# One core, a two-layer mixer kernel: the group loop in another order on all engines, banks exchanged, two products moved to GpSimd

## The chip, the cores and the metric

The kernel runs on one core of a Trainium2 chip. Its engines are TensorE (PE; its weight loads are shown apart as PEld), VectorE (DVE), ScalarE (ACT), GpSimd (POOL) and SyncE (SP), which only issues transfers here. Each engine takes its instructions in the order of its own program, and waits on semaphores that the others count up. The metric is the device time of one execution in microseconds (us), lower is better.

## The reference

Two layers, each with a mixer and a feed-forward part. What the loop of interest computes is the second layer's attention-like part and its feed-forward part, beside the first layer's feed-forward part of the tiles ahead:

```python
# first layer: x is the output of a gated scan
z = x @ ternary_quant(W_syn).T + b_syn
thresh = top_k(z, 102)[:, -1:]
hidden = where(z >= thresh, relu(z), 0)
x1 = layernorm(x + hidden @ ternary_quant(W_out).T + b_out)

# second layer, H=16 heads, DK=DV=128, M=64
q, k = rope(hs @ Wq.T), rope(hs @ Wk.T);  v = hs @ Wv.T;  g = hs @ Wg.T
s = clip(hs @ Ws1.T @ Ws2.T + bs2, -32, 32);  z = cumlogsumexp(s)
es, enz = exp(s), exp(-z)
A = tril(q @ k.T) * DK**-0.5
ok = enz * (A @ es);  qv = softmax(ok)
W2 = tril((qv * enz) @ es.T);  o = W2 @ v
o_g = o * rsqrt(mean(o*o) + EPS) * g_norm * (g * sigmoid(g))
out = o_g @ Wo.T      # and a feed-forward part with looked-up weights
```

## The kernel before

The 2 x 1024 positions are 16 tiles of 128. After a prologue (the scan, the weights, the first tiles of the first layer) a loop runs over the tiles i, and in each over four groups g of four heads (`tiles`, `step(i, g)`, `GROUPS`, `GH`). Tiles 0, 14 and 15 and a short end are written out, tiles 1 to 13 are a hardware loop. The same `step` exists once for each engine; the order of the calls in it is the order on that engine, written out by hand. Sequences are carried between tiles by states (`s_qk`, `csum`, `s_v`).

The group loop is a pipeline over three groups. In step g, TensorE does for the group itself: transposes of q and k (L639), the running sum of es (bank 3), transposes of es (L661), the product A (bank 4), the scores (`p_ok`) and the update of the state s_qk (`p_su`, bank 5). For the group before (`prv`, g-1): transposes of pr (L656), W2, o (banks 6 and 7), update of s_v (bank 5, `p_s2`). For the one before that (`prv2`, g-2): transposes of the gated o (L687), output projection (`p_wo`). For the next (`nxt`): projections of q and k (banks 0 and 1), of s, and last of g (bank 4) and v (bank 7). These two last projections are called the g/v projection below.

In between stand the pieces of the first layer: the split of xn into three bf16 parts on GpSimd (`l0_parts`, L1430/L1432, in g=1, for tile i+2), the product z (`l0_z`, banks 7 and 6, in g=1), the transposes of the hidden values (`l0_hT`, L509) and their product (`l0_out`) in g=1. The feed-forward products of the second layer lie in g=0 (down and gate) and g=3 (up).

VectorE does in a step: A with the mask (L1325), W2 with the mask (L1329), enz (L1336), the rope of the next group (L1278, L1279), s_qk (L1346), ox and its minimum (L1350, L1352), s_v (L1362), the clamp of s (L1367), the reciprocal of the softmax's sums (L1380), pr times it (L1385), the gate (1+tanh)*g (L1392), the scaled o (L1396). Between them lie the 25 steps that find the 102 largest of 1024 (MAX8, L1025, and MATCH_REPLACE8, L1022), dealt out by `TOP_OF` and the calls `some(n)`; those that are left stand at a step's end.

ScalarE copies results out of PSUM (L827), takes the exponentials (L966, L976), the squares of o (L971), v (L979) and the tanh of the gate (L985). GpSimd does the second half of the rope (L1511, L1512), pr = ox*enz (L1519), o*gate (L1526), and the mean and power of the squares (L1531, L1533).

`unit(eng, sem, i, g, nth, per_unit)` makes an engine wait until `sem` has been counted for group g of tile i; `reached` is the same for counts by tile. `N_SOFT` is the count of `v_soft` in a group.

Of the kernel before, what the change touches and what calls it, by code (L numbers as in the profile page):

```python
# [20 lines left out]
ALU = mybir.AluOpType  # L21
# [3 lines left out]
P = 128  # L25
D = 256
# [25 lines left out]
N_SOFT = 4  # L52
# [6 lines left out]
TOP_OF = {2: (0, 7), 3: (7, 17), 0: (17, 23), 1: (23, N_TOP - 1)}  # L59
# [34 lines left out]
def build(nc, a, out):  # L94
    with ExitStack() as ctx:
# [248 lines left out]
        v_og = sem("v_og")  # L344
# [138 lines left out]
        def _(pe):  # L483
# [148 lines left out]
            def step(i, g):  # L632
# [16 lines left out]
                if prv:  # L649

                    unit(pe, v_soft, i, g - 1, N_SOFT, N_SOFT)
# [23 lines left out]
                if now:  # L675

                    unit(pe, v_sg, i, g)
# [3 lines left out]
                if prv2:  # L681

                    unit(pe, v_og, i, g - 2)
                    if now:
                        unit(pe, c_cs, i, g)
                    for h in range(GH):
                        ins = pe.transpose(bank[:, 3, h * P:(h + 1) * P], o_gated[:, o_slot(h) * P:(o_slot(h) + 1) * P], ident[:])  # L687
                    ins.then_inc(p_ogT, 1)
# [39 lines left out]
                if now:  # L728

                    unit(pe, v_a, i, g)  # L730
                    unit(pe, v_su, i, g - GROUPS)
                    for h in range(GH):
                        s = (GH * g + h) * M
                        mm(bank[:, 4, h * M:(h + 1) * M], am[:, h * P:(h + 1) * P], es[:, g % 2, h * M:(h + 1) * M], True, False)
                        ins = mm(bank[:, 4, h * M:(h + 1) * M], qkT[:, h * P:(h + 1) * P], s_qk[:, s:s + M], False, True)
                    ins.then_inc(p_ok, 1)

                    unit(pe, c_esT, i, g)
                    unit(pe, v_w2, i, g - 1)
# [861 lines left out]
```

## Time and profile before

| | |
|---|---|
| time, median of 3 runs | 1610.49 us (1608.55 to 1610.8) |
| time of the profiled execution | 1608.64 us |
| its span, first to last instruction | 1606.8 us |
| TensorE busy | 1464.2 us, 91% |
| VectorE busy | 1349.3 us, 84% |
| ScalarE busy | 575.3 us, 36% |
| GpSimd busy | 547.0 us, 34% |

Busy time is the time in which an engine runs an instruction that computes or moves data. Waits are put down to the instruction that released them. A row of the order of time gives the start, the duration, the engine, the line of the kernel, the operation and, in brackets, how long the engine stood idle before it and what released it. All the matmuls go through one helper, L485, so they are told apart by the names of what they write and read (ScalarE's copies likewise: L827).

### The profile page before, as it was taken

To read this page: it belongs to the slowest core of one execution; us is meant where nothing else is said; L and a number is where in the kernel's file an instruction comes from. 1 tells how busy PE (TensorE), PEld (TensorE's weight loads), DVE (VectorE), ACT (ScalarE), POOL (GpSimd) and SP (SyncE) were. 2 spreads that over 40 slices of the span, in tenths; PEclk is the share of its full clock that TensorE was granted. 3 is DMA by queue.
4 is the path that set the end of the run, shared out by engine and by line. 5 is a ranking of instruction groups with operands and counts; after the bars stand their busy time and mean duration, and the time that the engine had idled before them with its cause. 6 is when DMAs were issued, how large, how long until landed. Compare 5 with 4: busy or idle time off the path is not lost.

```text
span 1606.8 us, 29357 instructions
## 1 busy us (share of the span) xinstructions
PE 1464.2 (91%) x9996; PEld 1042.4 (65%) x9996; DVE 1349.3 (84%) x1991; ACT 575.3 (36%) x1852; POOL 547.0 (34%) x621
## 2 busy tenths in 40 slices
PE   4776699999999999999999999999999999999997
PEld 2333367677677676766776766767667767677775
DVE  8999878889897979888898989798888979797553
ACT  2046333333333333333333332333333333323342
POOL 2103333333334233433333342334333343423231
PEclk9999799999999999999999999999999999999998
DMA  8050000000000000000000000000000000000000
GB/s 315 30 183 4 7 1 8 5 8 0 10 0 10 0 3 7 3 7 3 7 0 10 0 10 0 3 7 3 7 3 7 0 10 0 7 0 4 1 4 4
DMA packets 20303, 27.68 MB, mean 17 GB/s; under 512 B 2277, under 2 KB 18329, under 8 KB 19242
## 3 DMA queue, kind: packets, MB, share of 16 engines
q1 hardware_dynamic: 20266, 27.20, 5.0%
q8 instruction: 22, 0.36, 0.1%
q14 instruction: 15, 0.12, 0.0%
HBM read 23.00 MB, written 4.19 MB: 17 GB/s over the span
## 4 chain that ended last, share of the span: by engine, by line
PE 42%; DVE 33%; issue 16%; ACT 4%; POOL 3%; DVEq 1%; DMA 0%; POOLq 0%; ACTq 0%; SPq 0%
PE bank L485 38%; DVE zbuf L1022 8%; DVE top L1025 5%; DVE arena L1279 2%; DVE arena L1336 2%; DVE zbuf L1033 1%; DVE arena L1396 1%; POOL arena L1512 1%; DVE arena L1278 1%; DVE arena L1135 1%; DVE arena L1385 1%; ACT arena L827 1%; DVE arena L1329 1%; DVE arena L1320 1%; PE bank L509 1%
## 5 line engine op out<-in xcount | busy, mean ns | idle before, releaser
L827 ACT ACTIVATE arena<-bank 128x512 f32<-128x512 f32 (+2 forms) x400 | 205.8, 555 | 793.6 <-PE bank L485 527.4
L485 PE MATMUL bank<-arena 128*128 128x128 f32 (+3 forms) x3072 | 385.6, 283 | 12.7 <-DVE s_qk L1346 7.1
L485 PE MATMUL bank<-w_f,x_f 128*128 128x512 f16 x1536 | 358.8, 384 | 12.1 <-DVE arena L1313 10.6
L485 PEld LDWEIGHTS bank<-arena 128*128 128x128 f32 (+2 forms) x3072 | 325.0, 182 | 63.1 <-issue 26.1
L1511 POOL TENSOR_TENSOR arena<-arena 128x512 f32<-128x512 f32 x64 | 81.3, 1271 | 760.0 <-DVE arena L1279 549.3
L1025 DVE MAX8 top<-zbuf 128x8 f32<-128x1024 f32 x208 | 254.0, 1221 | 18.2 <-DVE zbuf L1022 10.2
L485 PEld LDWEIGHTS bank<-w_f,x_f 128*128 128x128 f16 x1536 | 143.5, 99 | 192.6 <-issue 20.3
L1022 DVE MATCH_REPLACE8 zbuf<-top,zbuf 128x1024 f32<-128x1024 f32 x192 | 231.6, 1206 | 0.0
L485 PE MATMUL bank<-wo,arena 128*128 128x256 f32 x512 | 127.9, 393 | 3.7 <-ACT arena L827 0.7
L1336 DVE RECIPROCAL arena<-csum 128x256 f32<-128x256 f32 x64 | 111.3, 1740 | 0.0
L485 PEld LDWEIGHTS bank<-wo,arena 128*128 128x128 f32 x512 | 93.3, 192 | 23.4 <-ACT arena L827 13.2
L485 PE MATMUL bank<-s_qk,arena 128*128 128x64 f32 x512 | 99.3, 276 | 0.0
L1526 POOL TENSOR_TENSOR arena<-arena 128x512 f32<-128x512 f32 x64 | 94.2, 1472 | 9.3 <-ACT arena L827 9.3
L966 ACT ACTIVATE arena<-arena,small 128x64 f32<-128x64 f32 x256 | 85.5, 337 | 31.2 <-DVE small L1352 31.1
L1385 DVE TENSOR_TENSOR arena<-arena,small 128x256 f32<-128x256 f32 x64 | 79.9, 1249 | 13.3 <-POOL arena L1519 12.4
L1278 DVE TENSOR_TENSOR arena<-bank,rope_now 128x1024 f32<-128x1024 f32 x64 | 77.4, 1210 | 12.2 <-PE bank L485 9.9
L485 PE MATMUL bank<-x_f,w_lut 128*128 128x128 f16 (+1 forms) x1152 | 73.8, 221 | 12.4 <-ACT arena L827 12.4
L1512 POOL TENSOR_TENSOR arena<-arena 128x512 f32<-128x512 f32 x64 | 82.2, 1285 | 0.0
L485 PEld LDWEIGHTS bank<-x_f,w_lut 128*128 128x128 f16 (+1 forms) x1152 | 65.3, 99 | 24.5 <-ACT arena L827 16.2
L485 PEld LDWEIGHTS bank<-s_qk,arena 128*128 128x128 f32 x512 | 78.1, 193 | 0.0
L1279 DVE TENSOR_TENSOR arena<-bank,rope_now 128x1024 f32<-128x1024 f32 x64 | 77.8, 1215 | 0.0
L971 ACT ACTIVATE arena<-arena 128x128 f32<-128x128 f32 x256 | 75.0, 295 | 0.0
(188 smaller groups left out, 2261.3 us busy)
## 6 DMA issues: line engine op xcount, KB each, us to landing
wo<-in_u SPq DMA_DIRECT2D x4, 512.0 KB, 5.6
x_in<-in_u SPq DMA_DIRECT2D x16, 128.0 KB, 2.0
w_f<-in_wqT SPq DMA_DIRECT2D x2, 1024.0 KB, 6.4
w_f<-in_wvT SPq DMA_DIRECT2D x2, 1024.0 KB, 5.8
xy_scratch<-wo SPq DMA_DIRECT2D x4, 512.0 KB, 10.5
wo<-in_woT SPq DMA_DIRECT2D x1, 2048.0 KB, 8.2
xy_in<-xy_scratch SPq DMA_DIRECT2D x16, 128.0 KB, 2.0
result<-x_in SPq DMA_DIRECT2D x16, 128.0 KB, 1.7
```

Of the source, the lines that this page charges most:

```text
L485: return pe.matmul(o, lhsT, rhs, start=start, stop=stop)
L827: return act.activation(o, i_, ACT.Copy, scale=scale)
L966: act.activation(x, x, ACT.Exp, bias=small[:, 0, h:h + 1], scale=-1.0, accum_out=small[:, 1, h:h + 1]).then_inc(c_soft, 1)
L1022: dve.match_replace(out=zw, in_to_replace=top8[:, r % 2, :], in_values=src, imm_value=LOW).then_inc(z_top, 1)
L1025: dve.max(out=top8[:, r % 2, :], in_=src).then_inc(z_top, 1)
L1278: tt(t1.rearrange("p (h a m) -> p h a m", a=2, m=64), v, cos, ALU.mult).then_inc(v_rope, 1)
L1279: tt(t2.rearrange("p (h a m) -> p h a m", a=2, m=64), v[:, :, ::-1, :], sin, ALU.mult).then_inc(v_rope, 1)
L1336: dve.reciprocal(enz, csum[:, g * 256:(g + 1) * 256]).then_inc(v_enz, 1)
L1385: tt(heads(pr, M), heads(pr, M), over(small[:, 2, :], M), ALU.mult).then_inc(v_soft, 1)
L1511: tt(half(qk, 0), half(t1, 0), half(t2, 0), ALU.subtract).then_inc(g_rope, 1)
L1512: tt(half(qk, 1), half(t1, 1), half(t2, 1), ALU.add).then_inc(g_rope, 1)
L1526: tt(to, o, sg[:, (g - 1) % 2, :].rearrange("p (q b n) -> p b q n", b=2, q=2), ALU.mult).then_inc(g_osg, 1)
```

## The change

- TensorE: in a step, the q/k projection comes right behind W2, and then the transposes of the gated o, the scores, the state product and the output projection. In g=3 the scores and the state product come ahead of the q/k projection, and the output projection follows the transposes. The g projection comes ahead of the v one.
- Banks: g goes to bank 7 and v to bank 4; the state product goes to the upper half of bank 4.
- ScalarE: the squares of o are taken in the following step, behind the copies of pT, esT and csum, into t1 in place of am; o's copy comes behind the exponentials; the tanh comes ahead of the copy of v.
- VectorE: the rope right behind enz (not in g=3), other places for the top-8 steps and another table of them, the reciprocal earlier; L1385 and L1396 are gone.
- GpSimd: pr times the reciprocal and the scaled o are computed here; mean and power of the squares move to the start of the following step, with the scaled o behind them.

```diff
-N_SOFT = 4
+N_SOFT = 3
-TOP_OF = {2: (0, 7), 3: (7, 17), 0: (17, 23), 1: (23, N_TOP - 1)}
+TOP_OF = {2: (0, 6), 3: (6, 14), 0: (14, 22), 1: (22, N_TOP - 1)}
...
 # TensorE
-                    unit(pe, v_soft, i, g - 1, N_SOFT, N_SOFT)
+                    unit(pe, g_pr, i, g - 1, 2, 2)
...
-                    unit(pe, v_sg, i, g)
+                    unit(pe, c_v, i, g)
                     for h in range(GH):
                         ins = mm(bank[:, 4, h * P:(h + 1) * P], qkT[:, 512 + h * P:512 + (h + 1) * P], qkT[:, h * P:(h + 1) * P], True, True)
...
+                if now and g == 3:
+                    scores()
...
+                    project(bank[:, 0, :], 0, n1)
+                    project(bank[:, 1, :], 1, n1).then_inc(p_qk, 1)
+                if prv2:
+                    unit(pe, g_og, i, g - 2)
...
+                        ins = pe.transpose(bank[:, 3, h * P:(h + 1) * P], o_gated[:, o_slot(h) * P:(o_slot(h) + 1) * P], ident[:])
+                    ins.then_inc(p_ogT, 1)
+                if now and g != 3:
+                    scores()
...
                     if now:
-                        unit(pe, c_v, i, g)
+                        unit(pe, v_sg, i, g)
...
-                    if now:
-                        unit(pe, v_su, i, g)
...
+                    project(bank[:, 7, :], 3, n1).then_inc(p_g, 1)
                     if now:
                         unit(pe, v_soft, i, g, 1, N_SOFT)
-                    project(bank[:, 4, :], 3, n1).then_inc(p_g, 1)
-                    project(bank[:, 7, :], 2, n1).then_inc(p_v, 1)
+                        unit(pe, v_su, i, g)
+                    project(bank[:, 4, :], 2, n1).then_inc(p_v, 1)
...
                     if tile2:
-                        unit(pe, c_v, i, g + 1)
+                        unit(pe, v_sg, i, g + 1)
                         l0_z(i + 2)
...
 # ScalarE, behind the copies of qT, kT, pT, esT and csum
+                if prv2:
+                    unit(act, c_o, i, g - 2, 1, 5)
+                    unit(act, g_r, i, g - 3, 1, 2)
+                    for w in range(GH):
+                        act.activation(t1[:, w * P:(w + 1) * P], o_sb[:, w * P:(w + 1) * P], ACT.Square,
+                                       accum_out=small[:, 4, w:w + 1]).then_inc(c_o, 1)
...
+                    unit(act, p_g, i, g + 1)
+                    unit(act, g_osg, i, g - 1)
+                    act.activation(sg[:, (g + 1) % 2, :], bank[:, 7, :], ACT.Tanh, scale=half_unscale).then_inc(c_th, 1)
                     unit(act, p_v, i, g + 1)
                     unit(act, p_s2, i, g - 1)
-                    act.activation(v_sb[:, (g + 1) % 2, :], bank[:, 7, :], ACT.Copy, scale=unscale).then_inc(c_v, 1)
+                    act.activation(v_sb[:, (g + 1) % 2, :], bank[:, 4, :], ACT.Copy, scale=unscale).then_inc(c_v, 1)
...
 # VectorE
-                    tt(heads(pr, M), heads(pr, M), over(small[:, 2, :], M), ALU.mult).then_inc(v_soft, 1)
...
-                    stt(r, r, 1.0, bank[:, 4, :], ALU.add, ALU.mult).then_inc(v_sg, 1)
-                if prv:
-                    unit(dve, g_r, i, g - 1, 2, 2)
-                    unit(dve, g_osg, i, g - 1)
-                    tt(heads(o_gated, P), heads(o_gated, P), over(small[:, 5, :], P), ALU.mult).then_inc(v_og, 1)
+                    stt(r, r, 1.0, bank[:, 7, :], ALU.add, ALU.mult).then_inc(v_sg, 1)
...
 # GpSimd
+                if prv2:
+                    unit(pool, c_o, i, g - 2, 5, 5)
+                    apart(pool)
+                    ts(small[:, 3, :], small[:, 4, :], 1.0 / DK, LN_EPS, ALU.mult, ALU.add).then_inc(g_r, 1)
+                    unit(pool, g_r, i, g - 2, 1, 2)
+                    tt(small[:, 5, :], small[:, 3, :], half_neg[:, 0:GH], ALU.pow).then_inc(g_r, 1)
...
+                    tt(o, o, small[:, 5, :, None].to_broadcast([P, GH, P]), ALU.mult).then_inc(g_og, 1)
...
-                    unit(pool, c_soft, i, g, GH, GH)
+                    unit(pool, v_soft, i, g, 3, N_SOFT)
                     unit(pool, p_pT, i, g - 1)
                     tt(pr, ox, enz, ALU.mult).then_inc(g_pr, 1)
+                    unit(pool, g_pr, i, g, 1, 2)
+                    p = pr.rearrange("p (h m) -> p h m", h=GH)
+                    tt(p, p, small[:, 2, :, None].to_broadcast([P, GH, M]), ALU.mult).then_inc(g_pr, 1)
```

TensorE in group g=2, from the product A on, before. L687 are the transposes of the gated o, `wo` is the output projection, `w_f32,x_f16` with x12 the q/k projection, the 128x64 rows are the scores:

```order
L485 MATMUL bank<-arena 128x128 [waits v_sg,c_qkT]
L485 MATMUL bank<-arena 128x128 x3
L687 MATMUL bank<-ident,arena 128x128 [waits c_cs,v_og]
L687 MATMUL bank<-ident,arena 128x128 x3
L485 MATMUL bank<-arena 128x128 [waits z_sb,c_esT,c_pT]
L485 MATMUL bank<-arena 128x128 x3
L485 MATMUL bank<-wo,arena 128x256 [waits c_ogT]
L485 MATMUL bank<-wo,arena 128x256 x3
L485 MATMUL bank<-w_f32,x_f16 128x512 x12
L485 MATMUL bank<-arena 128x64 [waits v_a]
```

The same place after the change (L736 are the transposes of the gated o):

```order
L485 MATMUL bank<-arena 128x128 [waits c_v,c_qkT]
L485 MATMUL bank<-arena 128x128 x3
L485 MATMUL bank<-arena 128x128 [waits z_sb,c_esT,c_pT]
L485 MATMUL bank<-arena 128x128 x3
L485 MATMUL bank<-w_f32,x_f16 128x512 x12
L736 MATMUL bank<-ident,arena 128x128 [waits c_cs,g_og]
L736 MATMUL bank<-ident,arena 128x128 x3
L485 MATMUL bank<-arena 128x64 [waits v_a]
```

The q/k projection has moved ahead of the transposes of o, which now wait for GpSimd (`g_og`) and not for VectorE (`v_og`); the output projection stands behind the scores.

GpSimd in group g=2, before, from the rope's second half to the power (the three rows in the middle belong to the first layer's norm):

```order
L1511 TENSOR_TENSOR arena<-arena 128x8x64 [waits p_su,v_rope]
L1512 TENSOR_TENSOR arena<-arena 128x8x64
L1452 TENSOR_TENSOR norm<-norm,rows 128x256 [waits z_v]
L1454 TENSOR_TENSOR norm<-norm,rows 128x256 [waits z_g]
L1459 TENSOR_TENSOR x<-norm,xy_in 128x256 [waits l_xy,z_g]
L1519 TENSOR_TENSOR arena<-arena 128x256 [waits p_pT,c_soft]
L1526 TENSOR_TENSOR arena<-arena 128x512 [waits p_ogT,v_sg,c_o]
L1531 TENSOR_SCALAR small<-small 128x4 [waits c_o,v_og]
L1533 TENSOR_TENSOR small<-small,half_neg 128x4 [waits g_r]
```

The same group after the change, from its first row to o*gate:

```order
L1506 TENSOR_SCALAR small<-small 128x4 [waits c_o]
L1508 TENSOR_TENSOR small<-small,half_neg 128x4 [waits g_r]
L1512 TENSOR_TENSOR arena<-arena,small 128x512 [waits g_osg,g_r]
L1443 TENSOR_SCALAR rs<-mv 128x1 [waits z_v]
L1445 TENSOR_TENSOR rs<-rs,half_neg 128x1 [waits z_g]
L1518 TENSOR_TENSOR arena<-arena 128x8x64 [waits p_su,v_rope]
L1519 TENSOR_TENSOR arena<-arena 128x8x64
L1448 TENSOR_TENSOR norm<-norm,rows 128x256 [waits z_v]
L1450 TENSOR_TENSOR norm<-norm,rows 128x256 [waits z_g]
L1455 TENSOR_TENSOR x<-norm,xy_in 128x256 [waits l_xy,z_g]
L1526 TENSOR_TENSOR arena<-arena 128x256 [waits p_pT,v_soft]
L1529 TENSOR_TENSOR arena<-arena,small 128x256 [waits g_pr]
```

Mean, power and the scaled o (L1506, L1508, L1512) stand at the head of the step; pr*enz (L1526) waits for `v_soft` from VectorE where it waited for `c_soft` from ScalarE, and pr*reciprocal (L1529) is new behind it.

VectorE in group g=2 around the reciprocal, before:

```order
L1362 TENSOR_TENSOR s_v<-s_v,bank 128x256 [waits p_s2]
L1367 TENSOR_SCALAR arena<-bank 128x256 [waits p_s2,c_es,p_s]
L1025 MAX top8<-zbuf 128x8 [waits z_top]
L1380 RECIPROCAL small<-small 128x4 [waits c_soft]
L1022 MATCH_REPLACE zbuf<-top8,zbuf 128x1024 [waits v_soft,z_top]
L1385 TENSOR_TENSOR arena<-arena,small 128x256 [waits g_pr]
```

After:

```order
L1020 MATCH_REPLACE zbuf<-top8,zbuf 128x1024 [waits z_top,z_hT]
L1023 MAX top8<-zbuf 128x8 [waits z_top]
L1368 TENSOR_TENSOR s_v<-s_v,bank 128x256 [waits p_s2]
L1373 TENSOR_SCALAR arena<-bank 128x256 [waits p_s2,c_es,p_s]
L1382 RECIPROCAL small<-small 128x4 [waits c_soft]
```

Two top-8 steps now stand ahead of s_v, the reciprocal follows the clamp at once, and it is still behind the wait for `p_s2`.

## Rows read from the trace of the kernel before

**Rows 1.** Busy time in one full tile (columns named in the header).

```profile
core 0: us, PE busy (x) PEld busy (x) DVE busy (x) ACT busy (x) POOL busy (x), PEclk, DMA share, GB/s
815.27:903.76 88.49, 84.64 (x602) 62.06 (x601) 77.88 (x116) 32.03 (x112) 32.34 (x38) 1.00 0.01 4
```

**Rows 2.** TensorE's waits, 300 to 1560 us: total, times, longest.

```profile
PE bank L485 <- ACT arena L827: 20.2, 44, 1.2
PE bank L485 <- DVE x_f L1204: 9.4, 13, 0.7
...
PE bank L485 <- DVE s_qk L1346: 5.0, 14, 0.4
```

**Rows 3.** TensorE in order of time, g=2 (start, us, engine, line).

```profile
855.11 1.16 PE L485 MATMUL bank<-arena 128*128 128x128 f32 x8
856.10 0.60 PE L687 MATMUL bank<-ident,arena 128*128 128x128 f32 x4
856.63 0.71 PE L485 MATMUL bank<-arena 64*128 64x128 f32 x8
857.39 1.99 PE L485 MATMUL bank<-wo,arena 128*128 128x256 f32 x8
...
867.34 2.77 PE L485 MATMUL bank<-w_f,x_f 128*128 128x512 f16 x12
869.94 1.04 PE L639 MATMUL bank<-ident,arena 128*128 128x128 f32 x8
870.81 0.60 PE L485 MATMUL bank<-arena,tri 128*128 128x256 f32 x2
...
873.60 2.29 PE L485 MATMUL bank<-x_f,w_lut 128*128 128x128 f16 x36 [0.81 <-ACT arena L827]
```

**Rows 4.** TensorE in order of time, the ends of g=0, g=1, g=3.

```profile
824.94 2.76 PE L485 MATMUL bank<-w_f,x_f 128*128 128x512 f16 x12
...
830.75 1.13 PE L485 MATMUL bank<-arena 128*128 128x128 f32 x8 [0.33 <-ACT arena L827]
...
842.94 2.77 PE L485 MATMUL bank<-w_f,x_f 128*128 128x512 f16 x12
845.92 1.09 PE L509 MATMUL bank<-ident,zbuf 128*128 128x128 f32 x8 [0.22 <-DVE zbuf L1033]
...
889.73 2.76 PE L485 MATMUL bank<-w_f,x_f 128*128 128x512 f16 x12
...
894.90 3.05 PE L485 MATMUL bank<-w_lut,arena 128*128 128x256 f32 x12 [0.23 <-ACT arena L827]
```

**Rows 5.** VectorE in order of time, g=2.

```profile
867.45 0.42 DVE L1362 TENSOR_TENSOR s_v<-s_v,bank 128x256 f32<-128x256 f32 x1 [1.28 <-PE bank L485]
...
869.26 0.16 DVE L1380 RECIPROCAL small<-small 128x4 f32<-128x4 f32 x1
```

**Rows 6.** GpSimd in order of time.

```profile
829.99 0.40 POOL L1430 CAST x_part<-xnT 128x256 bf16<-128x256 f32 x1
...
833.32 0.40 POOL L1430 CAST x_part<-xnT 128x256 bf16<-128x256 f32 x1 [0.17 <-POOL xnT L1432]
...
844.74 2.26 POOL L1526 TENSOR_TENSOR arena<-arena 128x512 f32<-128x512 f32 x1
...
869.84 0.73 POOL L1519 TENSOR_TENSOR arena<-arena 128x256 f32<-128x256 f32 x1
870.53 1.27 POOL L1526 TENSOR_TENSOR arena<-arena 128x512 f32<-128x512 f32 x1
...
872.21 1.02 POOL L1533 TENSOR_TENSOR small<-small,half_neg 128x4 f32<-128x4 f32 x1
```

**Rows 7.** ScalarE in order of time, end of g=2.

```profile
871.89 0.69 ACT L985 ACTIVATE arena<-bank,scales 128x512 f32<-128x512 f32 x1 [1.06 <-POOL arena L1526]
872.48 1.07 ACT L827 ACTIVATE arena<-bank 128x512 f32<-128x512 f32 x2
```

**Rows 8.** TensorE in order of time, first group of the loop.

```profile
185.54 1.19 PE L485 MATMUL bank<-arena,tri 128*128 128x256 f32 x2 [2.78 <-DVE csum L1259]
```

**Rows 9.** TensorE's waits, 0 to 300 us: total, times, longest.

```profile
PE bank L485 <- DVE arena L1313: 5.0, 2, 4.7
```

More of the change, by code:

```diff
@@ L343, in build @@
         g_r = sem("g_r")
-        v_og = sem("v_og")
+        g_og = sem("g_og")
         p_ogT = sem("p_ogT")
@@ L680, in step @@
                     ins.then_inc(p_a, 1)
-                if prv2:
-                    unit(pe, v_og, i, g - 2)
-                    if now:
[L685 to L688, printed above, removed]
+                if g == 3 and tile1:
+                    unit(pe, c_cs, i, g)
+                    l0_xT(i + 1)
                 if prv:
@@ L918, in step @@
                 now, nxt, prv, prv2, tile1, tile2 = parts(i, g)
-                p1 = (g - 1) % GROUPS
                 if now:
@@ L925, in step @@
                     copy(qkT[:, 512:1024], bank[:, 1, :]).then_inc(c_qkT, 1)
-                    unit(act, p_cs, i, g)
-                    copy(csum[:, g * 256:(g + 1) * 256], bank[:, 3, 0:256]).then_inc(c_cs, 1)
                 if prv:
@@ L967, in step @@
                 if prv:
-                    unit(act, c_o, i, g - 1, 1, 5)
-                    for w in range(GH):
-                        act.activation(am[:, w * P:(w + 1) * P], o_sb[:, w * P:(w + 1) * P], ACT.Square,
-                                       accum_out=small[:, 4, w:w + 1]).then_inc(c_o, 1)
+                    unit(act, p_o, i, g - 1)
+                    unit(act, g_osg, i, g - 2)
+                    unit(act, c_o, i, g - 2, 5, 5)
+                    copy(o_sb, bank[:, 6:8, 0:256]).then_inc(c_o, 1)
                 if nxt:
@@ L1342, in step @@
                     rope(i, g + 1)
+                if nxt and g != 3:
+                    next_rope()
+                    some(1)
                 if now:
@@ L1356, in step @@
                     renew(i + 1, [s_qk[:], csum[:]], reset_qk)
+                if nxt and g == 3:
+                    some(1)
+                    next_rope()
                 if g == 2 and tile1:
                     l0_norm(i + 1, 1)
+                if g >= 0:
+                    some(2)
                 if prv:
@@ L1373, in step @@
                     tt(o_fin[:], x, bank[:, 2, 0:D], ALU.add).then_inc(v_fin, 1)
-                some(1)
+                if now:
+                    unit(dve, c_soft, i, g, GH, GH)
+                    dve.reciprocal(small[:, 2, :], small[:, 1, :]).then_inc(v_soft, 1)
                 if g == 1 and tile1:
@@ L1377, in step @@
                     l0_hidden(i + 1)
[L1378 to L1385 removed]
                 if g == 2 and tile1:
                     l0_norm(i + 1, 2)
[L1388 removed]
+                some(2)
                 if nxt:
```

107 lines of the change are left out of this document (40 added, 67 removed).

## The prediction

> **What bounds the kernel now.** I read the busy time of one full tile first. [rows 1] is such a tile: 88.49 us, TensorE busy for 84.64 of them (96%), VectorE for 77.88 (88%), ScalarE and GpSimd for a third. So TensorE is the bound, VectorE is close behind, and all that reordering can take away is TensorE's idle time. The waits of TensorE between 300 and 1560 us (14.2 tiles) say how much that is: [rows 2] has the three largest, 20.2 us for ScalarE's copies, 9.4 for the low half of x (L1204), 5.0 for the state update (L1346), and all of them together are under 4 us a tile. Then I read the order of time in the group g=2 of that tile, instruction by instruction, since the change is an order. Each piece counts from its start to the start of the next: A takes 0.99 (855.11 to 856.10), the transposes of o 0.53, W2 0.76; the g/v projection 2.6 (867.34 to 869.94), and the q/k one is the same twelve matmuls [rows 3].
>
> The second point to see is the **tail of a group**. Let s be the start of the g/v projection. It is followed by the transposes of q and k, the running sum and the transposes of pr and es, and then TensorE needs ScalarE's copies of qT and kT. In g=0 that takes 824.94 to 830.75 = 5.81 us, in g=2 867.34 to 873.60 = 6.26, in g=3 889.73 to 894.90 = 5.17 [rows 3, 4]. The last one idles for 0.23, so TensorE's own work in a tail is about 4.9 us.
>
> **The change, part by part.**
>
> *Relief of VectorE.* Two products a group leave it (L1385, L1396). They save about 2 us a group of an engine that has 10.6 us of slack in a tile. It pays only where TensorE waits for VectorE. The wait for x (0.72 a tile, 9.4/13) goes, since in g=3 the scores now stand ahead of it and cover it. The wait of the state product for L1346 (5.0/14 = 0.36) goes, since that update moves out of bank 5. **-1.1 a tile.** The wait for the gated hidden values in g=0 stays: without the output projection and the transposes ahead of the q/k projection there is less cover, but the ScalarE copy that stood ahead of the tanh is gone as well. I take +0.1.
>
> *The tail.* The product pr*enz waited for the exponentials alone. Now both products of pr stand on GpSimd and wait for VectorE's reciprocal of the sums, and this stands behind s_v (+= bank 5), which waits for TensorE's last product before s. From s (867.34): s_v starts at 0.11, it and the clamp behind it, 0.42 long each and overlapping at their ends, take 0.67 from start to start, the reciprocal 0.16, so it ends at 0.95 [rows 5]; 0.15 to be seen by GpSimd; pr*enz 0.8 with the wait between the two, pr*reciprocal 0.7 (same size as L1519, 0.73), o*gate 1.27: s+3.9 [rows 6]. The tanh still waits for this product, since it frees its buffer, and it now stands ahead of the copy of v: tanh 0.59, v 0.59, two copies of qT and kT 1.07 and 0.05 to be seen [rows 7]: **s+6.3**, and 0.25 more in g=0, where the copy of xnT stands between. Against the tails of before: 6.5-5.8 = 0.7 in g=0, 0 in g=2 (there three products of the norm were in GpSimd's way already), 6.3-5.2 = 1.1 in g=3. **+1.8 a tile.** In g=1 the products of the feed-forward tile cover it.
>
> *The transposes of o.* They need r, power and scaling, which now all run in the next group: four squares on ScalarE (1.17) behind the copies of qT, kT, pT, esT and the sum, then on GpSimd r and power, which ended 1.43 behind o*gate at 870.53 (1.5 with a wait more), and 1.27 for a product of 128x512 [rows 6]. Let u be the start of A. In g=2 the copies are done at u+1.0, the squares at u+2.2, g_og at u+5.2; TensorE is there after A, W2 and the q/k projection at u+0.99+0.76+2.6 = u+4.35: **+0.9**. In g=1 the five instructions of the split of xn stand ahead on GpSimd. They took 829.99 to 833.72 = 3.73 and start when xnT is copied, at u-0.9 here: r begins at u+2.9, the scaled o is there at u+5.8: **+1.45**. g=0 (down and gate products first) and g=3 (up product and scores first) have 5 us more of cover. The VectorE version of this product stood beside idle time and cost TensorE nothing.
>
> *The output projection in g=3* now follows its transposes at once. Copy and hand-over take what W2 hid before (856.63 to 857.39): **+0.75**.
>
> *The exchanged banks, g=1.* Bank 7 now holds the gate. The product z of the tile after next overwrites it, so z waits for VectorE's product (1+tanh)*g and not for the copy of v. Before, z began when the eight transposes ahead of it (845.92, 1.09 with their overlapping end) were done, s+3.9 with s = 842.94 [rows 4]. Now: o*gate ends at s+4.2 (the last x_in sum stands ahead of the reciprocal and adds 0.33), tanh 0.65, product 0.7 and hand-overs: s+5.8. TensorE is there at s+4.2. **+1.65**, and the later reciprocal adds **0.2** to the wait for the hidden values (0.22 now).
>
> Sum for a tile: 1.8+0.9+1.45+0.75+1.65+0.2+0.1-1.1 = **+5.75 us**. Fourteen tiles (0 to 13) have it all: +80.5. Tile 14 has no split and no z: 5.75-0.55-1.65, and 1.3 more on the copy of hT, which queues behind tanh and v: +4.9. Tile 15 has nothing to cover its four tails (1.2 each), and 0.9 twice and 0.75: +7.3. The table of top-8 steps takes three steps out of the group before the first; TensorE waits there 4.7 us for VectorE [rows 9], so I take -4 of the 3 x 1.3. The drain: -1, since the exponentials come first. Together **+88**: from the profiled execution's 1608.64 (span 1606.8 and 1.8 around it) to **1697 us**. That execution lies 0.1% under the median of the runs, 1610.49, within their scatter. About 0.2% is what a measurement of this kernel can tell from no change.
>
> *A rule against the trace.* The product o*gate took 2.26 us at 844.74, beside VectorE's L1385 and L1033, and 1.27 at 870.53 [rows 6]. The Trainium skill says (SBUF — State Buffer, Who interferes with whom) that a VectorE instruction with two SBUF inputs and a GpSimd instruction that reads SBUF exclude each other for their whole length. The trace agrees here. By that rule L1385 and L1396 can't hold up GpSimd any more, and the new products run beside VectorE instructions that have one SBUF input, but for the one at L1033: the sum keeps 1.27. If the new products met the longer duration in g=1 and g=2 all the same, 1.0 twice a tile would be added, +32 us.
>
> **The rivals.**
> 1. *Faster: the new waits are covered and only VectorE's relief shows.* That is a matter of one place: o*gate must end at s+2.4 instead of s+3.9 in the tail, and the scaled o one microsecond sooner. It would be so if the exponentials, not the last state product, were what the reciprocal waits for, and VectorE's queue had passed s_v by then. For it: VectorE gets 8 us a tile freer, and the q/k projection, and with it the whole chain of the next group, stands 2.4 us earlier. Against: VectorE idled for 1.28 us at s_v for TensorE in g=2 already [rows 5]; freeing it makes it wait longer, not finish earlier. Price: -1.1 and another -0.7 of ScalarE's 20.2 for 16 tiles, -4: **1576 us**.
> 2. *The waits for g_og and for bank 7 are covered, the tail is not* (ScalarE's squares start earlier than I have them, or GpSimd's split is done by then): 5.75 less 0.9, 1.45 and 1.65 is 1.75 a tile, so with ends about **1637 us**.
> 3. *TensorE's clock falls in the new stalls.* After 2.78 us of idling the pair at 185.54 took 1.19 us [rows 8] instead of the 0.60 it takes in the loop (870.81, [rows 3]), twice as long, as at the lower of the clock's two levels. If that lasted for four such pieces it would cost some 1.7 us (my estimate from this pair). After stalls up to 0.97 the loop has a granted clock of 1.00 [rows 1]. The new stalls are 0.9 to 1.65, between the two. Four a tile at 1.7: +109 on top, **1806 us**.
> 4. *No change* (1610): needs the terms to cancel by chance.
>
> **How the numbers follow.** The structure of the waits is read from the code and is firm; what is soft is each term by 0.3 us or so, and whether one wait hides behind another, since TensorE that arrives late at one finds the next one shorter. Forecast 0.66, its own range 1660 to 1735 (4 to 8 us a tile, the upper one with the longer product); rival 1 0.11, rival 2 0.14, rival 3 0.06, no change 0.03. The range from 1635 to 1735 takes in rival 2 and leaves out 0.2. Faster 0.11, same 0.03, slower 0.86.
>
> **What would show it.** After: TensorE's busy time per tile unchanged near 84.6, a tile of 94 us. Waits of TensorE: new rows for GpSimd's scaled o at the transposes of o (about 2.3 a tile) and for VectorE's (1+tanh)*g at z (1.6); the wait for ScalarE's copies up from 1.4 to 3 or more; none for L1204 and L1346's successors. VectorE busy near 70 us a tile, waiting at s_v. In a tail, GpSimd's pr products begin 1.1 us after s. I am wrong if GpSimd finishes the scaled o before the q/k projection ends, or if the tails stay at 5 to 6 us.

## The result, and the profile after

The changed kernel takes **1692.82 us** (median of 4 runs, 1692.03 to 1694.16); the kernel before took 1609.52 beside it (4 runs, 1607.98 to 1610.8). The ratio is 1.0522, with a 95% interval of 1.0509 to 1.0534: 5.2% slower. The prediction was 1697, in a range of 1635 to 1735.

The span after is 1691.1 us. From the page, busy time and share of the span:

```profile
PE 1477.9 (87%) x9996; PEld 1051.1 (62%) x9996; DVE 1248.1 (74%) x1863; ACT 581.5 (34%) x1852; POOL 631.2 (37%) x749
```

VectorE has 101 us less to do (1349.3 before) and GpSimd 84 more, as meant. TensorE does the same 9996 matmuls. Where its time went is seen in stretches that begin with the transposes of the hidden values (L509), which come once in a tile: two neighbouring tiles, and then the fourteen from tile 0 to tile 14. The view is the busy time of windows, with the columns of [rows 1]:

```profile
696.68:789.65 92.97, 84.68 (x600) 62.21 (x600) 70.78 (x105) 32.42 (x112) 37.50 (x47) 1.00 0.01 4
789.65:884.30 94.65, 86.37 (x600) 62.84 (x600) 70.78 (x105) 32.41 (x112) 37.48 (x47) 0.98 0.01 4
228.06:1540.86 1312.80, 1196.70 (x8399) 875.02 (x8398) 992.28 (x1472) 453.44 (x1567) 521.00 (x639) 0.99 0.01 4
```

The same fourteen tiles before:

```profile
226.81:1465.56 1238.75, 1184.84 (x8400) 868.77 (x8398) 1076.31 (x1585) 448.38 (x1568) 449.04 (x528) 1.00 0.01 5
```

The fourteen tiles are 74.1 us longer: 62.2 of it is TensorE idling, 4.4 a tile, and 11.9 is TensorE busy for longer with the same work. The first two tiles above show what that second part is. A tile lasts 92.97 at a granted clock of 1.00, with the busy time of before, or 94.65 at 0.98, with 1.7 more of busy time. Seven of the fourteen are of the long kind.

TensorE's waits from 300 to 1560 us (total, times, longest):

```profile
PE bank L485 <- ACT arena L825: 47.4, 55, 2.9
PE bank L485 <- DVE arena L1392: 28.4, 13, 2.2
PE bank L736 <- POOL arena L1512: 11.4, 27, 0.5
PE bank L656 <- ACT xnT L825: 9.7, 13, 0.8
PE bank L485 <- DVE arena L1312: 8.6, 13, 0.7
PE bank L509 <- DVE zbuf L1031: 7.2, 14, 0.9
```

Against [rows 2], the wait for ScalarE's copies went from 20.2 to 47.4, the waits for bank 7 (L1392) and for the scaled o (L1512) are new, and those for x and for s_qk are gone.

The rows of the order of time that answer to [rows 3] and [rows 4] are these: the tail of g=0, the transposes of o in g=1, the end of g=1 with z, and the transposes and the tail of g=2 and g=3.

```profile
862.08 2.76 PE L485 MATMUL bank<-w_f,x_f 128*128 128x512 f16 x12
...
867.55 0.41 PE L656 MATMUL bank<-ident,arena 128*128 128x128 f32 x2 [0.75 <-ACT xnT L825]
...
868.43 1.80 PE L485 MATMUL bank<-arena 128*128 128x128 f32 x16 [0.26 <-ACT arena L825]
...
873.33 0.66 PE L736 MATMUL bank<-ident,arena 128*128 128x128 f32 x4 [0.40 <-POOL arena L1512]
...
881.08 2.76 PE L485 MATMUL bank<-w_f,x_f 128*128 128x512 f16 x12
884.30 1.09 PE L509 MATMUL bank<-ident,zbuf 128*128 128x128 f32 x8 [0.46 <-DVE zbuf L1031]
887.58 2.76 PE L485 MATMUL bank<-t_syn,x_part 128*128 128x512 bf16 x12 [2.18 <-DVE arena L1392]
...
900.84 0.66 PE L736 MATMUL bank<-ident,arena 128*128 128x128 f32 x4 [0.44 <-POOL arena L1512]
...
908.58 2.76 PE L485 MATMUL bank<-w_f,x_f 128*128 128x512 f16 x12
...
914.67 2.29 PE L485 MATMUL bank<-x_f,w_lut 128*128 128x128 f16 x36 [1.15 <-ACT arena L825]
...
926.27 1.99 PE L485 MATMUL bank<-wo,arena 128*128 128x256 f32 x8 [0.69 <-ACT arena L825]
...
930.94 2.76 PE L485 MATMUL bank<-w_f,x_f 128*128 128x512 f16 x12
...
937.14 3.05 PE L485 MATMUL bank<-w_lut,arena 128*128 128x256 f32 x12 [1.25 <-ACT arena L825]
```

The tails are now 862.08 to 868.43 = 6.35, 908.58 to 914.67 = 6.09 and 930.94 to 937.14 = 6.20, where they were 5.81, 6.26 and 5.17.

One tile earlier, z came behind the same wait and took 1.61 us more:

```profile
792.93 4.37 PE L485 MATMUL bank<-t_syn,x_part 128*128 128x512 bf16 x12 [2.18 <-DVE arena L1392]
```

That is the long kind of tile: the clock is at the lower of its two levels for most of z. The busy time of windows gives a granted clock of 0.61 for these 4.37 us (it is 1.00 for the 2.76 us of z at 887.58):

```profile
792.93:797.30 4.37, 4.37 (x13) 1.94 (x14) 0.00 (x0) 0.64 (x1) 0.00 (x0) 0.61 0.00 0
```

GpSimd at the end of g=1, in order of time, with the chain that z waits for:

```profile
882.44 0.73 POOL L1526 TENSOR_TENSOR arena<-arena 128x256 f32<-128x256 f32 x1 [3.25 <-DVE small L1382]
883.25 1.47 POOL L1529 TENSOR_TENSOR arena<-arena,small 128x256 f32<-128x256 f32 x1
884.68 1.26 POOL L1536 TENSOR_TENSOR arena<-arena 128x512 f32<-128x512 f32 x1
```

And VectorE in the same microseconds:

```profile
882.19 0.17 DVE L1382 RECIPROCAL small<-small 128x4 f32<-128x4 f32 x1
...
882.44 1.81 DVE L1031 SCALAR_TENSOR_TENSOR zbuf<-zbuf,thr 128x1024 f32<-128x1024 f32 x1
886.76 0.69 DVE L1392 SCALAR_TENSOR_TENSOR arena<-arena,bank 128x512 f32<-128x512 f32 x1 [2.51 <-ACT arena L978]
```

The products start 1.36 behind the start of the g/v projection (881.08), because the reciprocal stands behind s_v, the clamp and the sum of x_in. From there the order is fixed: both products, o*gate, the tanh that frees its buffer, (1+tanh)*g, and only then bank 7 is free for z.

### The profile page after: what moved, and what is told of

Read it like the earlier page. It is cut to its first block, busy times and chain, and to the rows that moved or that the text cites. A ratio compares the mean times of both kernels' runs of the same rounds, so it can differ in the third digit from the quotient of the medians.

```text
span 1691.1 us, 29248 instructions
## 1 busy us (share of the span) xinstructions
PE 1477.9 (87%) x9996; PEld 1051.1 (62%) x9996; DVE 1248.1 (74%) x1863; ACT 581.5 (34%) x1852; POOL 631.2 (37%) x749
## 4 chain that ended last, share of the span: by engine, by line
PE 33%; issue 23%; DVE 21%; POOL 15%; ACT 6%; POOLq 1%; DVEq 1%; DMA 1%; ACTq 0%; SPq 0%
PE bank L485 30%; POOL arena L1536 5%; DVE arena L1278 4%; POOL arena L1519 4%; DVE zbuf L1020 3%; POOL arena L1526 3%; DVE top L1023 3%; DVE arena L1334 2%; ACT arena L825 2%; DVE arena L1323 2%; DVE arena L1277 1%; ACT arena L978 1%; DVE arena L1133 1%; POOL arena L1518 1%; ACT arena L949 1%
## 5 line engine op out<-in xcount | busy, mean ns | idle before, releaser
L485 PE MATMUL bank<-arena 128*128 128x128 f32 (+3 forms) x3072 | 394.0, 283 | 10.4 <-ACT arena L825 7.3
L485 PEld LDWEIGHTS bank<-arena 128*128 128x128 f32 (+2 forms) x3072 | 331.3, 182 | 56.3 <-issue 25.7
L825 ACT ACTIVATE arena<-bank 128x512 f32<-128x512 f32 (+2 forms) x400 | 199.7, 551 | 409.3 <-PE bank L736 230.5
L1518 POOL TENSOR_TENSOR arena<-arena 128x512 f32<-128x512 f32 x64 | 81.4, 1273 | 385.9 <-PE bank L485 239.9
L1506 POOL TENSOR_SCALAR small<-small 128x4 f32<-128x4 f32 x64 | 12.5, 195 | 326.3 <-ACT arena L942 326.3
L1392 DVE SCALAR_TENSOR_TENSOR arena<-arena,bank 128x512 f32<-128x512 f32 x64 | 43.9, 686 | 82.9 <-ACT arena L978 82.9
L978 ACT ACTIVATE arena<-bank,scales 128x512 f32<-128x512 f32 x64 | 44.0, 687 | 170.3 <-POOL arena L1536 170.3
L1526 POOL TENSOR_TENSOR arena<-arena 128x256 f32<-128x256 f32 x64 | 46.6, 729 | 135.0 <-DVE small L1382 133.8
L1277 DVE TENSOR_TENSOR arena<-bank,rope_now 128x1024 f32<-128x1024 f32 x64 | 77.4, 1209 | 25.4 <-PE bank L485 25.4
L1039 DVE SCALAR_TENSOR_TENSOR norm<-bank,scales,xn_b 128x256 f32<-128x256 f32 x16 | 7.7, 482 | 107.3 <-PE bank L485 107.3
L1536 POOL TENSOR_TENSOR arena<-arena 128x512 f32<-128x512 f32 x64 | 81.4, 1272 | 5.6 <-ACT arena L825 5.6
```

The source lines that it names most:

```text
L485: return pe.matmul(o, lhsT, rhs, start=start, stop=stop)
L825: return act.activation(o, i_, ACT.Copy, scale=scale)
L1277: tt(t1.rearrange("p (h a m) -> p h a m", a=2, m=64), v, cos, ALU.mult).then_inc(v_rope, 1)
L1518: tt(half(qk, 0), half(t1, 0), half(t2, 0), ALU.subtract).then_inc(g_rope, 1)
L1526: tt(pr, ox, enz, ALU.mult).then_inc(g_pr, 1)
L1536: tt(to, o, sg[:, (g - 1) % 2, :].rearrange("p (q b n) -> p b q n", b=2, q=2), ALU.mult).then_inc(g_osg, 1)
```

## The experiments

Each was timed beside the kernel before, whose medians were 1607.36 us (e1 to e4), 1611.03 (e5, e6, e7, e10) and 1609.34 (e11).

**One part alone: the products (e5).** The kernel before, and only L1385 and L1396 moved to GpSimd.

```diff
 # VectorE
-                    tt(heads(pr, M), heads(pr, M), over(small[:, 2, :], M), ALU.mult).then_inc(v_soft, 1)
...
-                    tt(heads(o_gated, P), heads(o_gated, P), over(small[:, 5, :], P), ALU.mult).then_inc(v_og, 1)
 # GpSimd
-                    unit(pool, c_soft, i, g, GH, GH)
+                    unit(pool, v_soft, i, g, 3, N_SOFT)
...
+                    tt(p, p, small[:, 2, :, None].to_broadcast([P, GH, M]), ALU.mult).then_inc(g_pr, 1)
...
+                    tt(o, o, small[:, 5, :, None].to_broadcast([P, GH, P]), ALU.mult).then_inc(g_og, 1)
```

> The kernel before, with one part of the change alone: both products (pr times the reciprocal, the scaled o) on GpSimd, in the old order, the old banks, the old table. Theory (the products lengthen a chain that TensorE waits for; VectorE's relief is worth 1 us a tile): from the start of the g/v projection, the reciprocal ends at 2.2 us behind a top-8 step, the two products of pr and o*gate at 5.1, the copies of qT and kT at 6.9, the scaled o at 7.7, against tails of 5.8, 6.3 and 5.2 before: some 3 us a tile more, 1650 us (1635 to 1670), slower than before. Rival (VectorE is as much the bound as TensorE, and the move by itself is a gain that only the new order spoils): 1600 or less.

Measured 1664.25 us, ratio 1.0328 (1.0309 to 1.0347). TensorE in order of time, the tails of g=0 and g=2:

```profile
849.55 2.76 PE L485 MATMUL bank<-w_f,x_f 128*128 128x512 f16 x12
...
856.51 1.16 PE L485 MATMUL bank<-arena 128*128 128x128 f32 x8 [0.25 <-ACT arena L827]
...
892.85 2.76 PE L485 MATMUL bank<-w_f,x_f 128*128 128x512 f16 x12
...
899.90 3.88 PE L485 MATMUL bank<-x_f,w_lut 128*128 128x128 f16 x36 [2.12 <-ACT arena L827]
```

They are 6.96 and 7.05 us long (5.81 and 6.26 before), longer than in the changed kernel. In g=0 that is since a top-8 step still stands ahead of the reciprocal; in g=2 the reciprocal is ready at 894.93, and the products wait for the last product of the norm in GpSimd's queue until 895.4. Nearly two thirds of the loss (3.3 of 5.2%) come with the products alone. In the last row the up product took 3.88 instead of 2.29, after a wait of 2.12: the clock fell here too, which the expected time has no term for.

**One product back on VectorE (e2).** The changed kernel, with pr times the reciprocal on VectorE as before, ahead of (1+tanh)*g.

```diff
 # VectorE, ahead of (1+tanh)*g
+                    unit(dve, v_soft, i, g, 3, N_SOFT)
+                    unit(dve, g_pr, i, g)
+                    tt(heads(pr, M), heads(pr, M), over(small[:, 2, :], M), ALU.mult).then_inc(v_soft, 1)
 # GpSimd
-                    unit(pool, v_soft, i, g, 3, N_SOFT)
+                    unit(pool, c_soft, i, g, GH, GH)
...
-                    tt(p, p, small[:, 2, :, None].to_broadcast([P, GH, M]), ALU.mult).then_inc(g_pr, 1)
```

> Only one of the two products goes back: pr times the reciprocal on VectorE, behind the hidden values, and pr*enz on GpSimd waits for the exponentials again. The scaled o stays on GpSimd, the order and the banks stay as changed. Theory: o*gate then ends before the gate is projected, the tanh waits for TensorE only, the tails go down to 5 us (g=2 to 5.5), the wait for bank 7 vanishes and with it the falls of the clock: 5 us a tile and 12, so 1605 us (1595 to 1620). Rival (moving work off VectorE was right, giving 1.25 us a group back to it makes VectorE late): no better than the reciprocal moved alone, 1640 or more.

Measured 1619.92 us (1616.1 to 1642.23; the profiled execution is the longest, 22 us above the median), ratio 1.0076 (1.0045 to 1.0107). Nearly nine tenths of the loss hang on this one product and the wait that it brought. But it is 15 us above what I expected. Two tiles in the view of windows, and the start of g=3 in TensorE's order of time:

```profile
683.47:774.78 91.31, 87.39 (x600) 63.81 (x601) 73.13 (x110) 33.24 (x113) 34.15 (x42) 0.96 0.01 4
774.78:864.41 89.63, 85.73 (x600) 62.78 (x601) 73.13 (x110) 33.25 (x113) 34.12 (x42) 0.98 0.02 4
```

```profile
896.75 0.43 PE L485 MATMUL bank<-arena 128*128 128x64 f32 x2 [0.94 <-DVE arena L1323]
...
901.46 4.67 PE L485 MATMUL bank<-w_f,x_f 128*128 128x512 f16 x12
```

In this execution thirteen of the fourteen tiles have a granted clock under 1.00. The q/k projection took 4.67 instead of 2.76, or 3.83 in the shorter kind of tile. The nearest wait ahead of it is one of 0.94 us, for A with its mask. The other executions lost less: their granted clock over the whole run was 0.971 to 0.977, against 0.960 here, so the trace shows where the clock falls, and not how often it does in a typical execution.

**The same with that wait filled (e11).** Four dummy matmuls of 128x512 go ahead of it.

```diff
                 if now and g == 3:
+                    unit(pe, v_sg, i, g)
+                    for n in range(4):
+                        mm(bank[:, 7, :], w_f16[:, 0, 0, 0:P], w_f16[:, 0, 0, 0:512], True, True)
                     scores()
```

> The kernel with pr times the reciprocal back on VectorE (e2: 1619.92 us, ratio 1.0076) plus four dummy matmuls of 128x512 into bank 7 in g=3, behind W2 and ahead of the wait for A with its mask (L1323), where TensorE idled for 0.94 us in every tile. A projection has twelve of them in 2.6 us, so four take 0.87: they fill the wait and should not make a tile longer. In e2 the tiles lasted 89.6 and 91.3 us by turns, the longer ones with a q/k projection of 4.67 us instead of 2.76 at a granted clock of 0.5 right behind that wait. Theory, that the clock falls for the idling there: eight longer tiles x 1.66 = 13 us go, all tiles last 89.6 us, time 1607 us (1602 to 1611), ratio to the kernel before 0.995 to 1.0. Rival, that the longer tiles have another cause (VectorE's product of 1.4 us, a transfer): tiles go on by turns, 1618 us or more.

Measured 1607.37 us (10 runs), ratio 0.9985 (0.9972 to 0.9998). TensorE does more and the kernel is 12.6 us faster, median against median. TensorE in order of time, g=3, and the hidden values of that tile and the one before:

```profile
759.39 1.10 PE L509 MATMUL bank<-ident,zbuf 128*128 128x128 f32 x8 [0.29 <-DVE zbuf L1034]
...
847.45 1.09 PE L509 MATMUL bank<-ident,zbuf 128*128 128x128 f32 x8 [0.29 <-DVE zbuf L1034]
...
878.78 1.04 PE L485 MATMUL bank<-w_f 128*128 128x512 f16 x4
879.78 0.43 PE L485 MATMUL bank<-arena 128*128 128x64 f32 x2
```

A tile lasts 88.06 now, and nearly all of them do; one of 90.29 has a fall behind a wait of 1.06 for ScalarE. That is 1.6 and 3.3 under the two kinds of the traced execution of e2, so there each tile had one such loss or two. The expected time was met by luck: I took the shorter kind, 89.6, for a tile without a fall, and it was not, and I counted from the median, which had lost less to the clock than the traced execution. The run also says that the rest of the change taken together, the scaled o on GpSimd with it, costs nothing: 1607 against 1609. That each part of it costs nothing is not shown.

**The reciprocal ahead of s_v (e1).** The changed kernel, with the three lines of L1382 moved ahead of the wait for TensorE's last state product.

```diff
 # VectorE
+                if now:
+                    unit(dve, c_soft, i, g, GH, GH)
+                    dve.reciprocal(small[:, 2, :], small[:, 1, :]).then_inc(v_soft, 1)
                 if prv:
                     unit(dve, p_s2, i, g - 1)
```

> Only VectorE's reciprocal of the softmax's sums is moved, from behind s_v and the clamp to ahead of s_v. Theory (the tail hangs on the reciprocal behind s_v's wait for TensorE): GpSimd's pr*enz starts 1.0 us earlier in g=0, 0.7 in g=3, not in g=2 (the norm's products are in its way until then), and o*gate in g=1 1.1 earlier, so TensorE's wait for bank 7 falls from 2.2 to 1.1 us and its clock no longer falls there: 2.8 us a tile and some 12 for the clock, 1640 us (1630 to 1650). Rival (GpSimd's and ScalarE's own work sets the tail, the reciprocal is only one of several that come at the same time): less than 5 us, 1688 or more.

Measured 1627.94 us, ratio 1.0127 (1.011 to 1.0143): three quarters of the loss gone by moving an instruction of 0.17 us. The tails are 5.34, 5.94 and 5.54, 1.8 shorter in all, and the hidden values are waited for in two tiles only. A tile takes 89.55, which is 3.4 less where I had 2.8. The wait ahead of z shrank less than I expected, to 1.84 and not to 1.1, since TensorE comes to it earlier; the clock fell behind it in one tile of thirteen. The rest of what beats my 1640 lies at the end: from tile 14's hidden values on it is 142.9 us in place of 150.2. GpSimd and TensorE in order of time:

```profile
851.09 2.25 POOL L1536 TENSOR_TENSOR arena<-arena 128x512 f32<-128x512 f32 x1
...
855.20 2.54 PE L485 MATMUL bank<-t_syn,x_part 128*128 128x512 bf16 x11 [1.84 <-DVE arena L1392]
```

(With x11 the trace lacks the record of one of z's twelve matmuls, so the wait is some 0.2 us shorter than it reads.) The products now end before VectorE's L1031 is done, and it is o*gate that takes longer beside it, 2.25 instead of 1.26.

**The exchange of banks undone (e3).** The changed kernel, with g in bank 4 and v in bank 7 again, in this order, and the copies of v and of hT ahead of the tanh.

```diff
 # TensorE
-                    project(bank[:, 7, :], 3, n1).then_inc(p_g, 1)
+                    project(bank[:, 4, :], 3, n1).then_inc(p_g, 1)
...
-                    project(bank[:, 4, :], 2, n1).then_inc(p_v, 1)
+                    project(bank[:, 7, :], 2, n1).then_inc(p_v, 1)
...
-                        unit(pe, v_sg, i, g + 1)
+                        unit(pe, c_v, i, g + 1)
                         l0_z(i + 2)
```

> Only the exchange of banks and of order between v and gate is undone: gate in bank 4, v in bank 7, copy of v ahead of the tanh; A waits for the gate's product, z and o for the copy of v. Theory: z waits no more (2.2 us a tile in g=1), the clock doesn't fall there (12 us in all), and the copy of v is off the tail, 0.6 in each of g=0, 2, 3: 4 us a tile, 1625 us (1615 to 1635). Rival (A now waits for VectorE's product, which ends as late as the copies did): the tails don't shorten, 1650.

Measured 1626.42 us, ratio 1.0124 (1.0104 to 1.0144). z no longer waits, and the tails are 5.77, 5.49 and 5.62, as ScalarE copies v while it would wait for o*gate. The hidden values are what is late next (TensorE in order of time):

```profile
851.44 1.09 PE L509 MATMUL bank<-ident,zbuf 128*128 128x128 f32 x8 [0.91 <-DVE zbuf L1032]
```

A tile takes 89.33. One of 91.03 has a fall of the clock behind a wait of 1.92 for the hidden values. e1 and e3 take back 65 and 66 us of 83 each. They don't add up: e7 below, which has both and three changes more, takes back 111. Both shorten the same chain from the reciprocal to bank 7.

**The wait ahead of z filled (e4).** Nine dummy matmuls of 128x512 in g=1, ahead of the wait for bank 7.

```diff
+                        unit(pe, g_rope, i, g + 1, 2, 2)
+                        for n in range(9):
+                            mm(bank[:, 0, :], x_f16[:, 0, 0:P], w_f16[:, 0, 0, 0:512], True, True)
                         unit(pe, v_sg, i, g + 1)
                         l0_z(i + 2)
```

> Nine matmuls without a use (128x128 times 128x512, f16, some 1.95 us, into bank 0, which the next transposes overwrite) stand on TensorE in front of its wait for bank 7 in g=1; nothing else differs. Theory: TensorE's idling of 2.2 us there makes the clock fall in about every second tile, and costs 1.6 us each time; with the idling filled the granted clock stays at 1.00 through the loop, and the time falls by some 12 us to 1681. Rival (the clock falls for another reason, or the idling is not what counts): no change, 1693, or a few us more for the added work.

Measured 1685.12 us, ratio 1.0487 (1.0461 to 1.0512). TensorE in order of time:

```profile
878.68 2.11 PE L485 MATMUL bank<-w_f,x_f 128*128 128x512 f16 x9
881.26 2.54 PE L485 MATMUL bank<-t_syn,x_part 128*128 128x512 bf16 x11 [0.47 <-DVE arena L1395]
```

The tiles take 92.92 to 92.98 (but for 92.65 and 92.82 at the ends and one of 93.86), all at a granted clock of 1.00, none 94.65. So the long tiles were the clock, and a tile at full clock is as long as it was. The median gains 7.7 us and not the 12 I expected. The traced execution took 1682.71, with a granted clock of 0.986 over the run. Two of the other three took 1687.53 and 1688.84, at 0.983 and 0.980, so the clock still fell somewhere in them; where, no trace shows.

**The output projection of g=3 behind o (e6).** It needs the transposed o, whose copy it then doesn't wait for.

```diff
-                if prv2:
+                if prv2 and g != 3:
                     unit(pe, c_ogT, i, g - 2)
...
                     ins.then_inc(p_o, 1)
+                if prv2 and g == 3:
+                    unit(pe, c_ogT, i, g - 2)
```

> The changed kernel with the output projection of g=3 put behind o, so that the copy of the transposed o is covered. Theory: TensorE's wait of 0.69 us there goes, 16 times: 11 us less, 1682. Rival (VectorE's queue ends the next wait at the same time anyway, at s_v, where it idles only 0.25 to 0.4 us): half of it, 1687 or more.

Measured 1673.79 us, ratio 1.0396 (1.0376 to 1.0416). One tile in the view of windows:

```profile
504.12:596.34 92.22, 84.61 (x600) 62.12 (x601) 70.79 (x105) 32.30 (x112) 37.49 (x47) 1.00 0.01 4
```

The term is 0.75 a tile, as predicted. The other 8 us came from the clock, without anything done for it: z still waits 28.4 us in 13 tiles and takes 2.76 in each of them. Only one tile, of 95.58, shows a fall, behind a wait of 2.02 in g=3.

**The split of xn later (e10).** In g=1 the five instructions of the split of xn (L1426, L1428) go behind the scaled o.

```diff
 # GpSimd
-                if g == 1 and tile2:
-                    l0_parts(i + 2)
...
                     tt(o, o, small[:, 5, :, None].to_broadcast([P, GH, P]), ALU.mult).then_inc(g_og, 1)
...
+                if g == 1 and tile2:
+                    l0_parts(i + 2)
```

> The changed kernel with GpSimd's split of xn in g=1 put behind the scaled o. Theory: the wait of the transposes of o in g=1 (0.40 us) goes, since only the squares then stand ahead; no more than 0.4 x 14 = 6 us, 1687. Rival (the squares on ScalarE hold it up as much as the split): 1692, no change.

Measured 1690.18 us, ratio 1.049 (1.0471 to 1.051). The wait for the scaled o in g=1 is gone, yet a tile is only 0.13 shorter (92.83 or 94.53). The hidden values took part of the rest: 0.61 in place of 0.46 (TensorE in order of time), and behind that z waits the same 2.18.

```profile
879.35 1.09 PE L509 MATMUL bank<-ident,zbuf 128*128 128x128 f32 x8 [0.61 <-DVE zbuf L1031]
```

**All of it together (e7).** e3, e6 and e10 in one, the reciprocal between the two top-8 steps that stand ahead of s_v, and two more steps of the top 8 in g=3, because e3 made the hidden values late:

```diff
-TOP_OF = {2: (0, 6), 3: (6, 14), 0: (14, 22), 1: (22, N_TOP - 1)}
+TOP_OF = {2: (0, 6), 3: (6, 16), 0: (16, 22), 1: (22, N_TOP - 1)}
```

> Meant to be faster than the changed kernel and than before: the changed order with the two products on GpSimd, but gate and v back in banks 4 and 7 with v copied ahead of the tanh, the reciprocal between the two top-8 steps ahead of s_v, the output projection of g=3 behind o, the split of xn behind the scaled o, and two top-8 steps moved from g=0 to g=3, where VectorE idles for 3 us. Theory: from the 1626 of the banks alone, 0.5 less in three tails, 0.5 at the hidden values, 0.7 in g=3 and 0.4 in g=1, 3 us a tile less: 1580 us (1570 to 1600), under the 1608 of before. Rival (VectorE's queue becomes the bound between g=0 and g=1 once TensorE waits less): 1605 to 1620.

Measured **1581.32 us** (1577.97 to 1584.55), ratio 0.9823 (0.9797 to 0.9848): 1.8% faster than the kernel before, 6.6% faster than the changed one. One tile, and TensorE's waits from 300 to 1560 us:

```profile
820.00:906.50 86.50, 83.75 (x600) 61.98 (x599) 72.01 (x109) 32.73 (x112) 36.01 (x47) 1.00 0.01 5
```

```profile
PE bank L485 <- ACT arena L834: 13.5, 45, 1.2
PE bank L485 <- DVE arena L1322: 10.7, 14, 0.8
PE bank L736 <- POOL arena L1522: 9.7, 31, 1.0
```

ScalarE's copies are waited for 13.5 us (47.4 in the changed kernel, 20.2 before), and there is no wait ahead of z or for the hidden values.

## Why the prediction was right, and where it was not

The sum was 88 us and the time 4 us under it. That it came out so close is luck, since two misses cancelled: the waits were taken too large, and the clock was left out. By its own terms, in us for a tile:

| term | predicted | measured |
|---|---|---|
| three tails | +1.8 | +1.4 |
| wait for the scaled o, g=1 and g=2 | +2.35 | +0.84 |
| output projection in g=3 | +0.75 | +0.69 |
| bank 7 ahead of z | +1.65 | +2.18 |
| hidden values (L509) | +0.2 | +0.24 |
| gated hidden values (L1312) | +0.1 | +0.23 |
| waits for x and s_qk gone | -1.1 | -1.1 |
| sum | +5.75 | +4.48 |
| clock | none | +0.85 |

The measured terms are the waits shown above, less those of before. Their sum is that of a tile at full clock, 92.97 less 88.50; the last row is 11.9 over 14 tiles. The wait for the gated hidden values was 0.43 before and is 0.66 now. The sign that TensorE's busy time stays near 84.6 held in seven tiles; in the other seven it was 86.2 to 86.4.

*The scaled o is the term that was mis-sized most.* In g=1 the step puts its end at u+5.8, with u the start of A. With u = 868.43 it ended near u+4.9. The product took 1.04, not 1.27: its second operand is one number per head and not a full tile, and the products of pr show the same difference (L1529 0.61, L1526 0.73). The split of xn took 3.20 (867.66 to 870.86), not 3.73. TensorE got there at u+4.5. In g=2 the step had TensorE at u+4.35, and it came at u+4.56. e10 adds that without the 0.40 in g=1 a tile is only 0.13 shorter.

*Bank 7 was mis-sized the other way.* z began 6.5 behind the start of the g/v projection, not 5.8. The difference is one duration: L1529 took 1.47 here, 0.61 in the other groups. VectorE's L1031 ran from 882.44 to 884.25 beside it. By the Trainium skill (SBUF — State Buffer, Who interferes with whom) a VectorE instruction with two SBUF inputs and a GpSimd one that reads SBUF don't run at once. The trace agrees: L1031, which took 1.29 at its shortest, took 1.81, and L1529 0.86 too long; in e1, where L1529 keeps its 0.61, it is o*gate that takes 1.0 longer beside L1031. The prediction named L1033, which is now L1031, as the exception, but kept 1.27 in the sum: the longer duration stands only in the upper end of its range.

*The tails* went as the step has them: up by 0.54 and 1.03 in g=0 and g=3, and -0.17 in g=2. e5 and e1 show the cause from both sides: moving the products alone makes the tails long, and moving the reciprocal alone makes them short again.

*The ends.* The prologue seems to gain its 4. The wait for the top-8 steps, in TensorE's order of time before and after:

```profile
140.82 1.06 PE L509 MATMUL bank<-ident,zbuf 128*128 128x128 f32 x8 [1.50 <-DVE zbuf L1033]
...
196.25 5.30 PE L485 MATMUL bank<-w_f,x_f 128*128 128x512 f16 x12 [4.68 <-DVE arena L1313]
```

```profile
142.17 1.07 PE L509 MATMUL bank<-ident,zbuf 128*128 128x128 f32 x8 [1.50 <-DVE zbuf L1031]
...
195.86 2.76 PE L485 MATMUL bank<-w_f,x_f 128*128 128x512 f16 x12 [1.30 <-DVE arena L1312]
```

The projection ends at 198.62 instead of 201.55, although the execution was 1.35 behind at the row above, where none of the moved work has run: 4.3 gained. The wait shrank by 3.4, which is the term. But the clock is in these rows too: the projection took 5.30 before and 2.76 after, while the up product ahead of it took 2.68 before and 4.01 after. And the gain is gone by tile 0's hidden values: from the row above to there it is 85.99 us before and 85.89 after, with a granted clock of 0.81 where it was 0.91 (201 to 228 us). The step left the clock out here as well.

From tile 14's hidden values to the end it is 150.2 us against 141.2, so +9.0. The terms for this stretch are g=2 and g=3 of tile 14 (2.75), its copy of hT (1.3), the wait for x gone (-0.7), tile 15 (7.3) and the drain (-1), together 9.65. The sum is near, and its parts are not all right: the copy of hT is waited for 2.91 instead of 1.20, with a fall of the clock behind it (5.38 instead of 3.69 for the product), and the transposes of o in tile 15's four groups, to which the prediction gave 0.9 twice, wait for nothing.

*The rivals.* The first, that the waits are covered, fell by the waits themselves. The third, the clock, got 0.06 and was true in part: a fall costs about the 1.7 us that were estimated from the pair of [rows 8], but in the loop it came in seven of fourteen tiles and behind one wait, not behind four a tile. e4 shows it: with this wait filled, the long tiles are gone. Against the second, all three of the waits that it wanted covered were there.

*Which part of the change costs what.* With the one product back and the clock kept up (e11) the changed order as a whole is as fast as the kernel before. With the product kept, its cost depends on where the reciprocal stands (e1) and on who waits behind it for a bank (e3).

## What to carry to other kernels

An operation moved to an idle engine takes its inputs' waits along: before moving it, look at what its new queue makes wait, and where the producer of its smallest input stands in its own queue (here 0.17 us of reciprocal behind a state update cost 65 us). When two buffers are exchanged, look for the next writer of each, in another stage and another tile. And when a sum of waits comes out right, look at the busy time too: dividing a stretch into idle and busy time showed in one line that 12 of 74 us were not waits at all.

## What was not expected of the hardware

The clock falls behind short waits, and not behind each of them. Behind the same wait of 2.18 us ahead of z it fell in seven tiles of thirteen, mostly by turns, when a tile at full clock lasts 92.97 us, and in none of thirteen when it lasts 92.2 (e6). Behind 1.84 it fell once in thirteen tiles (e1). Yet it fell each of the thirteen times behind 0.94 in the traced execution of e2 (and not the one time behind 0.85), where short transposes and products of 64 rows stand ahead of the wait and 128x64 products behind it; the other executions of e2 lost less. With the wait filled, no fall shows behind it in the traces (e4, e11), though it still fell at other places: one tile of e11, and somewhere in two executions of e4. Why the fall comes by turns was not tried. And a GpSimd product of 128x512 took 1.04 us with one number per head as its second operand, 1.27 with a full tile (L1512 and L1536, 64 of each).
